# The order of read-out and injection in a selective-scan kernel: VectorE's product with C before the next state's injection

**Trace summary.** One profiled execution on the slowest core, in us unless ns is written; L12 is line 12 of the kernel. 1 busy time (PEld: TensorE's weight loads), 2 busy tenths in 40 slices (PEclk: granted clock), 3 DMA queues, 4 the chain that ended last, 5 costly groups with the idle time before them and its releaser, 6 DMA issues.

```text
span 719.5 us, 6644 instructions
## 1 busy us (share of the span) xinstructions
PE 597.8 (83%) x1729; PEld 327.3 (45%) x1729; DVE 560.1 (78%) x629; ACT 339.4 (47%) x520; POOL 335.0 (47%) x170
## 2 busy tenths in 40 slices
PE   4999998888787876876999987887788668769996
PEld 3666644444433543433665543443354324436663
DVE  2352649999999999999536599999999999993111
ACT  3554676344645434333246843454654334324442
POOL 1042423465475753465633155744668445546022
PEclk9999999699988967889899988988888878889999
DMA  8600301000000003000003101000000030000400
GB/s 256 184 2 0 118 0 61 30 30 0 1 1 0 0 1 118 0 0 1 0 3 117 60 21 38 0 0 1 0 0 0 0 118 0 0 0 0 163 0 15
DMA packets 16188, 24.10 MB, mean 33 GB/s; under 512 B 2214, under 2 KB 10844, under 8 KB 16156
## 3 DMA queue, kind: packets, MB, share of 16 engines
q1 hardware_dynamic: 16156, 23.76, 10.0%
HBM read 22.58 MB, written 1.18 MB: 33 GB/s over the span
## 4 chain that ended last, share of the span: by engine, by line
DVE 32%; PE 22%; issue 8%; ACT 1%; DVEq 1%; POOLq 0%; POOL 0%; ACTq 0%
DVE state L819 19%; PE ye_ps L545 9%; PE z_ps L586 8%; DVE read L827 5%; DVE inject L777 4%; PE c_ps L602 2%; DVE y_part L709 1%; DVE dtu L811 1%; PE b_ps L602 1%; PE ms_ps L656 1%; PE ms_ps L619 0%; DVE u L799 0%; DVE xres L770 0%; DVE dt L807 0%; PE fs_ps L565 0%
## 5 line engine op out<-in xcount | busy, mean ns | idle before, releaser
L457 ACT ACTIVATE hid<-z_ps,vec_cols 128x512 f32<-128x512 f32 x256 | 174.2, 685 | 264.0 <-PE z_ps L586 262.8
L545 PE MATMUL ye_ps<-hid,w 128*128 128x512 f32 x512 | 283.9, 642 | 1.3 <-DVE y_sum L709 1.2
L403 POOL TENSOR_TENSOR y_ssm<-y_ssm,read 128x1024 f32<-128x1024 f32 x64 | 177.4, 2771 | 221.8 <-DVE read L827 221.8
L819 DVE TENSOR_TENSOR_SCAN state<-decay,inject 128x512 f32<-128x512 f32 x128 | 262.5, 2089 | 0.3
L586 PE MATMUL z_ps<-f_xhi,w_hi 128*128 128x512 f32 x256 | 177.3, 693 | 1.1 <-ACT f_xhi L434 1.1
L392 POOL TENSOR_TENSOR y_sum<-y_sum,y_part 128x512 f32<-128x512 f32 x56 | 96.1, 1716 | 114.3 <-DVE y_part L709 113.9
L545 PEld LDWEIGHTS ye_ps<-hid,w 128*128 128x128 f32 x512 | 105.6, 207 | 32.8 <-issue 6.1
L586 PE MATMUL z_ps<-f_xlo,w_hi 128*128 128x512 f32 x256 | 110.5, 432 | 2.6 <-DVE f_xlo L724 2.6
L586 PE MATMUL z_ps<-f_xhi,w_lo 128*128 128x512 f32 x256 | 110.1, 430 | 0.0
L467 ACT ACTIVATE decay<-dt,a_neg 128x512 f32<-128x512 f32 x128 | 85.0, 712 | 20.0 <-DVE state L819 17.9
L602 PE MATMUL b_ps<-bc,spread 64*128 64x512 f32 x64 | 35.5, 554 | 70.4 <-DVE inject L777 70.3
(11 more groups left out here) (97 smaller groups left out, 377.0 us busy)
## 6 DMA issues: line engine op xcount, KB each, us to landing
mask_bc<-mask_dram SPq DMA_DIRECT2D x32, 512.0 KB, 4.9
w<-in_L_ffn_W_dram SPq DMA_DIRECT2D x4, 512.0 KB, 6.9
xres<-in_L_attn_x_dram SPq DMA_DIRECT2D x4, 256.0 KB, 6.3
decay<-in_L_ffn_W_dram SPq DMA_DIRECT2D x4, 256.0 KB, 4.0
inject<-in_L_ffn_W_dram SPq DMA_DIRECT2D x4, 256.0 KB, 6.6
out_dram<-xres SPq DMA_DIRECT2D x4, 256.0 KB, 7.6
state<-in_L_attn_in_proj_w_dram SPq DMA_DIRECT2D x1, 256.0 KB
outp_sb<-n_L_attn_out_proj_w_dram SPq DMA_DIRECT2D x1, 128.0 KB
```

Source lines behind the costliest of these rows:

```text
L403: nc.gpsimd.tensor_tensor(y_ssm[:, :, :], y_ssm[:, :, :], read[:, st % 2, :, :], ALU.add)\
L457: nc.scalar.activation(hid[:, st % NHB, :], z_ps[st % 2][:, :], ACT.Relu, bias=vec_cols[:, st:st + 1]).then_inc(f_relu, 1)
L545: nc.tensor.matmul(ye_ps[e % 2][:, :], w2[:, e, ht, :], hid[:, i % NHB, :], start=(ht == 0), stop=(ht == HT - 1)).then_inc(f_down, 1)
L819: nc.vector.tensor_tensor_scan(state[:, st % 2, h, :], decay[:, st % 2, h, :], inject[:, st % 2, h, :], 0.0, ALU.mult, ALU.add).then_inc(m ...
```

**Old kernel.**

| what | value |
|---|---|
| time, median of 3 | 722.82 us (722.22 to 722.88) |
| span of the profiled execution | 719.5 us |
| that execution's granted TensorE clock, mean | 0.889 |
| VectorE busy | 560.1 us (78%) |
| TensorE matmul busy | 597.8 us (83%) |
| ScalarE busy | 339.4 us (47%) |
| GpSimd busy | 335.0 us (47%) |
| scans, L819 | 128, 262.5 us, mean 2089 ns |
| products with C, L827 | 64, 77.3 us, mean 1208 ns |
| injections, L777 | 64, 76.3 us, mean 1191 ns |
| additions to y_ssm on GpSimd, L403 | 64, 177.4 us, mean 2771 ns |

**Reference program.**

```python
x = x + 0.5 * ffn(layernorm(x))     # all 8 experts, top-2 mask, mean over experts
x = x + mixer(layernorm(x))
x = x + 0.5 * ffn(layernorm(x))
# inside the mixer, for every token t:
da = jnp.exp(dt_t[:, :, None] * a)
dbu = dt_t[:, :, None] * b_t[:, None, :] * u_t[:, :, None]
state = da * state + dbu
y_t = jnp.einsum('bds,bs->bd', state, c_t)
```

**Patch.** In each state VectorE's product with C comes before the injection of the next state, where it came after it. No operation, operand or wait is otherwise altered.

```diff
                         nc.vector.tensor_tensor_scan(state[:, st % 2, h, :], decay[:, st % 2, h, :],
                                                      inject[:, st % 2, h, :], 0.0, ALU.mult, ALU.add).then_inc(m_scan, 1)
-                    if st + 1 < S:
-                        inject_step(m, st + 1)
                     dve.wait_ge(m_scan, NH * n + NH)
                     dve.wait_ge(m_C, n + 1)
                     if st >= 2 or h2 == 1:
                         dve.wait_ge(m_sum, S * m + st - 1)
                     nc.vector.tensor_tensor(read[:, st % 2, :, :], state[:, st % 2, :, :], halves(c_ps), ALU.mult).then_inc(m_read, 1)
+                    if st + 1 < S:
+                        inject_step(m, st + 1)
```

**Forecast.** The prediction took VectorE as the bound where states run, its scans slowed by GpSimd's additions to y_ssm. Gain 54 less 13 for dependences and 13 for TensorE is 28 us, so 695 us, between 676 and 714.

**After the run.**

| what | before | after |
|---|---|---|
| time, median | 722.74 us (4 runs, 722.22 to 722.88) | 687.13 us (4 runs, 686.08 to 692.99) |
| span of the profiled execution | 719.5 us | 685.4 us |
| that execution's granted TensorE clock, mean | 0.889 | 0.918 |
| VectorE busy | 560.1 us | 520.0 us |
| scans, L819 | 262.5 us | 211.7 us |

A forecast was written before the change was run, and what follows sets the result against it.

The forecast's parts named there:

- VectorE is the bound where the states run: Where the states run, from 240 to 345 us, VectorE is busy 104.59 us and TensorE 79.31 us.
- The injection in between takes 1.1 us off each overlap, 54 us in all: Between product with C and scans: gain of 1.0 us for a state without y_part, 0.85 us averaged over 64 states.
- The injection doesn't mind the addition: The injection reads one operand from PSUM; beside an addition to y_sum it took 1.19 us, as its mean is.
- Two new dependent neighbours cost 13 us: Product waits for the second scan's end, scan for the injection's: 0.1 us twice in 64 states, 13 us.
- TensorE's later start and its share of the bound take 13 us more: TensorE gets b_ps back 1.1 us later; product may wait where an expert unit separates B and C rows: 13 us.
- The way to a slower kernel: TensorE's start paid in full in each state: VectorE pays 1.1 us in 60 states, 66 us in place of 13, giving 748 us; chance of slower 0.07.

**Why the prediction was right.**

The prediction was 695 us, 676 to 714; the measured time is 687.13 us. The main cause of the 35.6 us is that GpSimd's addition to y_ssm and VectorE's scans don't run at once (a scan of 1.2 us took 3.31 us with an addition in front of it), and that the addition now starts beside the injection, which reads one operand from PSUM and doesn't exclude it. In a state with nothing else in between, a pair of scans takes 3.37 us where it took 4.45 us; all scans together take 211.7 us where they took 262.5 us. With the addition cut to 8 of 512 tokens the old order took 609.0 us and the new one 629.6 us, so without the addition the new order has nothing to give. With an injection that reads only SBUF the new order was 10.7 us slower than the old (745.9 for 735.2 us), not 35.6 us faster.

- *VectorE is the bound where the states run.* Right. With the addition cut down in the old order, VectorE's busy time fell by 110.5 us, 96.2 us of it in the scans, and the kernel became 112.8 us faster.
- *The injection in between takes 1.1 us off each overlap, 54 us in all.* Right, and 3 us too high: the scans' total fell by 50.8 us. The average is below the 1.1 us of a single state because of the additions to y_sum that follow the one to y_ssm. Before, such a pair of scans took 4.46 us, and the addition to y_sum was held until they ended (2.19 us recorded, where 1.27 us is its time alone); after, a pair with that addition inside it took 4.43 us, so such a state gained next to nothing.
- *The injection doesn't mind the addition.* Right, 1.21 us beside it, but only half of what is needed. An injection from SBUF took 1.22 us as well; GpSimd waited for it instead, and its additions' total rose from 153.2 to 208.5 us. What matters is that neither holds up the other.
- *Two new dependent neighbours cost 13 us.* Right in sum, otherwise made up. Scan to product costs 0.11 us in the 60 states in which an injection used to stand between; injection to scan costs 0.21 us, but only in the 20 states in which nothing else stands between the two (counted in the timelines: 22 such starts after, 2 before). With 2.2 us for slightly longer products and injections that is 6.6 + 4.2 + 2.2 = 13.0 us.
- *TensorE's later start and its share of the bound take 13 us more.* This term was mis-sized: TensorE held VectorE up for 2.1 us ahead of the product, nearly all of it in two of 64 states. Once the matmuls of an expert unit stood between TensorE's B row and C row (0.79 us of idle time; the row names the scan, but that had ended at 139.13 us, and the C row at 139.82 us), and once the out-projection did (1.36 us):

```profile
139.91 1.22 DVE L825 TENSOR_TENSOR read<-state,c_ps 128x1024 f32<-128x1024 f32 x1 [0.79 <-DVE state L819]
...
232.74 1.22 DVE L825 TENSOR_TENSOR read<-state,c_ps 128x1024 f32<-128x1024 f32 x1 [1.36 <-PE c_ps L602]
```

  TensorE itself waited 12.3 us longer for the injection (70.3 to 82.6 us) but 18.3 us less for the product (26.6 to 8.3 us), and hardly any of it reached VectorE.
- *What the sum left out.* VectorE's other instructions with two SBUF operands grew by about 3 us together (`f_xlo` 4.3 us, `u` and `gexp` 2.5 us each, `gkeep` 1.1 us more, `mask`, `gshift` and `conv` 7.4 us less).
- *The sum with the measured terms.* 50.8 - 13.0 - 2.1 - 3.0 = 32.7 us, against 34.1 us between the two spans and 35.6 us between the medians. So the 8 us between forecast and result come from the TensorE term, 11 us smaller than allowed for; 6 us of that were taken back by the smaller gain in the scans and the term left out, and 1.4 to 2.9 us are not assigned. The forecast was as near as this partly because its errors had opposite signs.
- *The way to a slower kernel: TensorE's start paid in full in each state.* It didn't come: 66 us were feared and about 2 us measured. Even with the addition cut down, when TensorE is closer to the bound (545 of 608 us busy), the new order's whole cost was 20.5 us, the dependences among it.

The split of the costs into dependences and TensorE's part is read from two traces and not isolated by a run of its own. No run changed the place of TensorE's B rows.

**What to carry to other kernels.**

Where GpSimd and VectorE both work on SBUF, look at what VectorE does in the microseconds after it releases GpSimd. Put there an instruction with an operand in PSUM, if there is one, and the instructions with two SBUF inputs later. These runs show it for products with one operand in SBUF and one in PSUM; with an injection that reads only SBUF the same move was a loss of 10.7 us. Even an added, useless 1.07 us instruction with an operand in PSUM gave two thirds of its time back here (46.0 of 68.9 us). A group of instructions whose mean duration is far above its least (here the scans, 2089 for 1191 ns) is the sign to look for, and asking for the neighbours one at a time shows who waited for whom. The move has a price in dependences, 0.11 to 0.21 us each, so it pays only while the overlap that it removes is larger.

**What the runs showed of the hardware.**

- Where VectorE has two inputs in SBUF and GpSimd reads SBUF, the one that begins first runs through and the other waits for its end. A scan of 1.2 us took 3.31 us behind an addition of 2.36 us, and an addition of 2.36 us took 3.29 us behind an injection of 1.22 us. The recorded duration of the second one includes its wait, so neither engine shows idle time, and both look busy.
- The size of the GpSimd instruction doesn't decide whether it waits: an addition of 16 columns took 632 ns on the mean when released into a scan, 251 ns when released beside an instruction with an operand in PSUM.
- A product with one operand in PSUM and a GpSimd addition don't wait for each other: 62 injections took 1.21 to 1.22 us beside other work of GpSimd in the new order, and the additions' median there was 2.37 us and their least 2.34 us.
- A single SBUF input isn't always enough: `f_var`, 0.17 us alone, took 0.47 and 0.48 us beside an addition to y_sum.
- With GpSimd idle a pair of scans took 2.32 to 2.34 us in each of the kernels.
